# The first counting loop before the statistics of x, K and V high parts beside it, all V tiles behind the loops

### Which function is being tuned?

```python
xn = _layernorm(x, axis=-1)                       # x: 625 x 512
# graph part, three layers: sums over the 10,625 edges
msg = h[src]
s = jax.ops.segment_sum(msg, dst, num_segments=N_NODES)
cnt = jax.ops.segment_sum(jnp.ones((src.shape[0], 1), h.dtype), dst, num_segments=N_NODES)
h = prelu(layer_norm(residual + (s / jnp.maximum(cnt, 1.0)) @ Wl.T + bl + h @ Wr.T))
# linear attention with normalised rows
qkv = rmsnorm(xn) @ w_qkv                         # K, V and Q are 625 x 512 each
k = softmax(k over nodes); q = softmax(q over channels); context = k @ v; out = context @ q
x = x + graph + rmsnorm(out @ w_out + b_out)
# 128 experts, each with a 512 x 512 weight: most of the time
out = jnp.einsum('btn,btd,nde->bte', attn, x, value_weight)
x = x + out @ out_W.T + out_b
```

### Which lines change?

- The first counting loop, on TensorE and VectorE, moves ahead of the statistics of x and of the turning of x. The second loop moves to behind the first two turned tiles, where the first was, and each later loop moves up one place between the K jobs.
- ACT takes one square root of a constant early, then makes the high parts of K's and of V's weights, then copies the first block's counts, all in front of the square roots of the variances.
- VectorE takes the low part of the first block's counts between the statistics and the reciprocal of their roots.
- POOL makes the low part of V's weights in one instruction after the second loop, not in two halves after the second and the third.
- The five V tiles run one after another behind the last K job.

```diff
 gpsimd:
             pool.wait_ge(counted, 1)
             split_stage(stage_k)
-            pool.wait_ge(stage_hi, stage_v + 1)
-            for half in range(2):
-                at = slice(HALF * half, HALF * half + HALF)
-                hi, lo = split_w[stage_v]
-                pool.wait_ge(counted, 2 + half)
-                ins = pool.tensor_tensor(lo[:, at, :], raw[stage_v][:, at, :], hi[:, at, :].bitcast(F32),
-                                         ALU.subtract)
-            ins.then_inc(stage_split, 1)
+            pool.wait_ge(counted, 2)
+            split_stage(stage_v)
 scalar:
             act.wait_ge(eps_ready, 1)
+            act.activation(root_eps[:, :], ln_eps[:, :], ACT.Sqrt)
+            split_stage(stage_k)
+            split_stage(stage_v)
+            adj_hi_of(0)
             act.wait_ge(var_ready, T)
...
             xr_hi(0, 2)
-            split_stage(stage_k)
-            adj_hi_of(0)
             xr_hi(2, 2)
             xr_hi(4, 1)
+            adj_hi_of(1)
             for i in range(T):
                 act.activation(h[:, i, :], h[:, i, :], ACT.Identity, scale=ln_rstd[:, i:i + 1],
                                bias=xr_apply[:, 1, i:i + 1]).then_inc(xn_ready, 1)
-            split_stage(stage_v)
             act.wait_ge(mem_loaded, 32)
-            adj_hi_of(1)
+            adj_hi_of(2)
             k_exp_of(0)
-            adj_hi_of(2)
+            adj_hi_of(3)
             k_exp_of(1)
-            adj_hi_of(3)
+            adj_hi_of(4)
             k_exp_of(2)
+            k_exp_of(3)
             split_stage(stage_q)
             hi_of(("v", 0), v_r[0][:, 0, :], bank("v", 0)[0:TP, :])
-            adj_hi_of(4)
-            k_exp_of(3)
 vector:
+            onehot_loop(0)
             dve.wait_ge(x_loaded, 32)
             for i in range(T):
                 x_stats(i)
+            adj_lo_of(0)
             ln_rstd_of(0, T - 1)
...
-            onehot_loop(0)
+            onehot_loop(1)
             xr_lo(0, 2)
-            adj_lo_of(0)
             xr_lo(2, 2)
             xr_lo(4, 1)
-            onehot_loop(1)
+            adj_lo_of(1)
+            onehot_loop(2)
             dve.wait_ge(mem_loaded, 32)
             k_max_of(0)
-            adj_lo_of(1)
-            onehot_loop(2)
+            adj_lo_of(2)
+            onehot_loop(3)
             k_sum_of(0)
             k_max_of(1)
-            adj_lo_of(2)
-            onehot_loop(3)
+            adj_lo_of(3)
+            onehot_loop(4)
             k_sum_of(1)
             k_max_of(2)
-            adj_lo_of(3)
-            onehot_loop(4)
+            adj_lo_of(4)
             k_sum_of(2)
             k_max_of(3)
-            adj_lo_of(4)
 tensor:
+            count_block(0)
             turn_xr(0)
             turn_xr(1)
-            count_block(0)
+            count_block(1)
             for i in range(2, T):
                 turn_xr(i)
             pe.wait_ge(stage_split, stage_k + 1)
             k_job(0)
-            count_block(1)
+            count_block(2)
             k_job(1)
-            count_block(2)
+            count_block(3)
             k_job(2)
-            count_block(3)
+            count_block(4)
             k_job(3)
             pe.wait_ge(stage_split, stage_v + 1)
             pe.wait_ge(adj_split, 4)
-            project(("v", 0), 0, stage_v, xr_c)
-            count_block(4)
-            for i in range(1, T):
+            for i in range(T):
                 project(("v", i), i, stage_v, xr_c)
```

More of the change, by code:

```diff
@@ L269, in gps_kernel @@
         ln_eps = sb("ln_eps", [TP, 1])
+        root_eps = sb("root_eps", [TP, 1])
         a_col = sb("a_col", [128, 1])
@@ L1029, in _ @@
             dve.tensor_copy(bounds[:, :, :], bounds_f[:, :, :]).then_inc(bank_free, 1)
[L1031 to L1044, removed]
             dve.wait_ge(bank_free, after("range", 1))
@@ L1090, in _ @@
             onehot_loop(0)
+            dve.wait_ge(x_loaded, 32)
+            for i in range(T):
+                x_stats(i)
+            adj_lo_of(0)
+            ln_rstd_of(0, T - 1)
+            dve.wait_ge(xr_norm_ready, 1)
+            link(dve.scalar_tensor_tensor(out=xr_norm[:, 1, :], in0=xr_norm[:, 0, :], scalar=1.0 / ROOT_D,
+                                          in1=ln_rstd[:, 0:T], op0=ALU.mult, op1=ALU.mult))
+            link(dve.tensor_scalar(xr_norm[:, 1, :], xr_norm[:, 1, :], RMS_EPS / ROOT_D, None, ALU.max))
+            link(dve.reciprocal(xr_apply[:, 0, :], xr_norm[:, 1, :]))
+            link(dve.scalar_tensor_tensor(out=xr_apply[:, 1, :], in0=mean_var[:, 0:T, 0], scalar=-1.0,
+                                          in1=ln_rstd[:, 0:T], op0=ALU.mult, op1=ALU.mult))
+            dve.tensor_tensor(xr_apply[:, 2, :], xr_apply[:, 0, :], ln_rstd[:, 0:T], ALU.mult)
+            dve.tensor_tensor(xr_apply[:, 3, :], xr_apply[:, 0, :], xr_apply[:, 1, :], ALU.mult)\
+               .then_inc(xr_scale_ready, 1)
+            onehot_loop(1)
             xr_lo(0, 2)
-            adj_lo_of(0)
             xr_lo(2, 2)
             xr_lo(4, 1)
-            onehot_loop(1)
+            adj_lo_of(1)
+            onehot_loop(2)
             dve.wait_ge(mem_loaded, 32)
             k_max_of(0)
-            adj_lo_of(1)
-            onehot_loop(2)
+            adj_lo_of(2)
+            onehot_loop(3)
             k_sum_of(0)
             k_max_of(1)
-            adj_lo_of(2)
-            onehot_loop(3)
+            adj_lo_of(3)
+            onehot_loop(4)
             k_sum_of(1)
             k_max_of(2)
-            adj_lo_of(3)
-            onehot_loop(4)
+            adj_lo_of(4)
             k_sum_of(2)
             k_max_of(3)
-            adj_lo_of(4)
             dve.wait_ge(adj_split, T)
```

### Where does the old version spend its time?

The page is one execution under the profiler, slowest core; times in us unless marked ns, Lnnn a source line. Parts: engine busy times, 40 slices in busy tenths (PEclk is TensorE's granted clock), DMA queues, the critical chain, the costliest instruction groups (busy, mean ns, idle before and its releaser), DMA issues.

```text
span 1951.9 us, 28998 instructions
## 1 busy us (share of the span) xinstructions
PE 1901.1 (97%) x8749; PEld 1532.1 (78%) x8749; DVE 1583.6 (81%) x2090; ACT 587.9 (30%) x670; POOL 727.2 (37%) x329
## 2 busy tenths in 40 slices
PE   5999988999999999999999999999999999999998
PEld 5988777777777777777777777777777777777777
DVE  6855777988888888888888888888888888888886
ACT  3242335223323232232332222332323223233221
POOL 1125545433333333333333333333333333333330
PEclk9989999999999999999999999999999999999999
DMA  4111211222222222222222222222222222222211
GB/s 148 44 30 62 81 44 43 86 85 77 86 86 84 78 85 86 86 86 86 86 78 84 80 81 85 77 86 86 85 77 85 86 86 86 86 86 78 83 58 44
DMA packets 46805, 153.46 MB, mean 79 GB/s; under 512 B 5384, under 2 KB 5509, under 8 KB 46396
## 3 DMA queue, kind: packets, MB, share of 16 engines
q1 hardware_dynamic: 46780, 153.13, 24.3%
HBM read 151.83 MB, written 1.28 MB: 78 GB/s over the span
## 4 chain that ended last, share of the span: by engine, by line
PE 93%; DVE 4%; DMA 1%; issue 1%; ACT 1%; POOL 0%; SPq 0%; DVEq 0%; ACTq 0%
PE psum L1406 29%; PE psum L1405 29%; PE psum L1407 29%; PE psum L1466 2%; PE psum L1615 2%; DMA xm<-x 1%; PE psum L1427 1%; DMA h<-x 0%; DVE bn L978 0%; DVE attn L1304 0%; DVE h L1250 0%; DVE h L1253 0%; DVE r_lo L953 0%; DVE h L988 0%; POOL w_lo L582 0%
## 5 line engine op out<-in xcount | busy, mean ns | idle before, releaser
L1355 DVE SCALAR_TENSOR_TENSOR h<-psum,attn,h 125x512 f32<-125x512 f32 x819 | 606.1, 747 | 230.6 <-PE psum L1407 227.8
L1405 PE MATMUL psum<-w_hi,r_hi 128*125 128x512 f32 x1626 | 644.2, 396 | 6.8 <-DVE h L1322 4.5
L1406 PE MATMUL psum<-w_hi,r_lo 128*125 128x512 f32 x1626 | 645.6, 397 | 0.0
L1407 PE MATMUL psum<-w_lo,r_hi 128*125 128x512 f32 x1626 | 644.0, 396 | 0.0
L661 POOL TENSOR_TENSOR t_all<-raw 128x1024 f32<-128x1024 f32 x126 | 306.2, 2430 | 798.6 <-DVE unit_lo L953 676.6
L1405 PEld LDWEIGHTS psum<-w_hi,r_hi 128*125 128x125 f32 x1626 | 303.8, 187 | 86.1 <-issue 4.9
L1406 PEld LDWEIGHTS psum<-w_hi,r_lo 128*125 128x125 f32 x1626 | 302.7, 186 | 76.0
L1407 PEld LDWEIGHTS psum<-w_lo,r_hi 128*125 128x125 f32 x1626 | 302.2, 186 | 76.3
L1406 PE MATMUL psum<-unit_hi,r_lo 128*125 128x512 f32 x882 | 350.5, 397 | 0.0
L1405 PE MATMUL psum<-unit_hi,r_hi 128*125 128x512 f32 x882 | 349.7, 396 | 0.0
L1407 PE MATMUL psum<-unit_lo,r_hi 128*125 128x512 f32 x882 | 348.6, 395 | 0.0
(11 more groups left out here) (197 smaller groups left out, 1230.0 us busy)
## 6 DMA issues: line engine op xcount, KB each, us to landing
raw<-L_ffn_value_weight SPq DMA_DIRECT2D x252, 512.0 KB, 3.7
raw<-L_mix_w_qkv SPq DMA_DIRECT2D x3, 1024.0 KB, 10.6
raw<-L_gnn_Wr_t SPq DMA_DIRECT2D x3, 1024.0 KB, 9.9
raw<-L_gnn_Wl_t SPq DMA_DIRECT2D x3, 1024.0 KB, 6.3
raw<-L_ffn_value_weight SPq DMA_DIRECT2D x2, 1024.0 KB, 4.8
xm<-x SPq DMA_DIRECT2D x1, 1250.0 KB
out<-xm SPq DMA_DIRECT2D x5, 250.0 KB
h<-x SPq DMA_DIRECT2D x1, 1120.0 KB
```

What stands on the lines that cost most here:

```text
L1355: dve.scalar_tensor_tensor(out=h[:, t, :], in0=bank_at(PAIR_BANK[name])[0:TP, :], scalar=weight(p, kind, t), in1=h[:, t, :], op0=ALU.mult, ...
L1405: pe.matmul(dest, lhs[0], rhs[0], start=start, stop=False, **more)
L1406: pe.matmul(dest, lhs[1], rhs[0], start=False, stop=False, **more)
L1407: return pe.matmul(dest, lhs[0], rhs[1], start=False, stop=stop, **more)
```

### How fast was the old version?

| | us |
|---|---|
| median of three runs | 1953.78 (1953.23 to 1954.39) |
| the profiled execution, its own time | 1954.02 |
| span of its trace | 1951.9 |
| TensorE busy in the span | 1901.1 (97%) |
| VectorE busy in the span | 1583.6 (81%) |
| bounds of the counting loops cast to integers (line 1029) | from 5.89, for 0.16 |
| x landed, first statistics begin (line 978) | 10.92 |

### What was expected?

The core mostly waits for x until 10.92 us, then TensorE and VectorE are hardly idle together. A gain of 4.5 us at the first K job, less 0.5 for the V tile, nets 4.0: 1949.8 us, range 1946 to 1953.6.

### Did it help?

The edit hardly moved the run time (-0.15%).

| | before | after |
|---|---|---|
| median of 20 runs, us | 1953.82 | 1949.47 |
| lowest to highest | 1949.70 to 1958.31 | 1946.96 to 1954.11 |
| span of the trace | 1951.9 | 1945.9 |
| TensorE busy, share of the span | 1901.1 (97%) | 1901.4 (98%) |

The ratio of the times, after to before, is 0.9985, with a 95% interval of 0.9979 to 0.9992: the kernel became faster by 2.9 us (1.6 to 4.1).

A forecast was written before the change was run, and what follows sets the result against it.

The forecast's parts named there:

- The case that was held likeliest: Whole kernel: faster by over 0.2%, chance 0.50, against 0.42 for within 0.2% and 0.08 for slower.
- What is taken out ahead of the K jobs shifts the rest: From the first turned tile on, TensorE and VectorE hardly idle together, so time removed earlier should shift everything, expert loop included.
- The first loop runs from 7.5 to 16.2 us: During the wait for x: bounds are there at about 6 us; VectorE needs 8.5 us, ending near 16.2.
- From the statistics to the first normalised tile 6.3 us: Behind the first loop: 6.3 us against 7.15 before, without the table load but with the counts' low part.
- The second loop ends near 35 us: Behind the first tile and two turned tiles: ends near 35 us, as TensorE starts slow after its pause.
- the low parts of x hold the first K job 4.4 us longer: Ahead of the first K job: x's later low parts start behind the second loop, about 4.4 us before it.
- 1.9 us later than forecast: First normalised tile: forecast from about 22.6 us, 4.5 us later than in the kernel before.
- not 44.3: End of the first K job: near 44.3 us, same work done at 48.83 before, a gain of 4.5 us.
- The V tile between the loops hid about 1 us, of which 0.5 were charged: K job and loop: 13.5 us with a V tile, 11.9 without; tile 2.8 us, hiding about 1, 0.5 charged.
- The other side, 1956 us, if V's weight lands late: ACT, ahead of the roots: a late V weight, with slow TensorE after pauses, eats the gain; no separate chance given.

### Why was the prediction right, and where its steps missed?

**The main cause of the outcome.** While x was being loaded the core had almost nothing to do, and the first counting loop needs nothing of x: it runs there now. With the new order of the loops, but the high parts of K's and V's weights put back to their old places, the kernel was still faster (ratio to the kernel before 0.9968, 0.9957 to 0.9980), and the work up to the V tiles was done 4.0 us earlier than before; in the old order, with K's weights made early, the ratio was 0.9998 (0.9988 to 1.0009) and that point came 0.6 us earlier. Both kernels took the square root of a constant early, so the early load of its table is not the cause either. In the changed kernel it came 3.83 us earlier (94.70 against 98.53 us), and 4.1 in a second trace. The 2.9 us (1.6 to 4.1) that were timed are this shift, or a little less. The forecast was a gain of 4.0 us and a time of 1949.8 us; the time measured is 1949.47 us, and by the ratio the 4.0 us lie near the upper end of the interval. The case that was held likeliest, faster by over 0.2%, is not the one the ratio shows: it is 0.15%. That the time came so close is in part luck, as errors of the steps below cancelled.

**What is taken out ahead of the K jobs shifts the rest.** Held, as a mean, within the interval. Behind the V tiles the two traces of the same changed kernel differed by 1.7 us over the next 220 us, so a pair of traces tells the shift itself, and only many runs tell the time. The granted clock stood at 0.95 over that stretch in the kernel before and in both traces after, but its low stretches lay at other places. That these places make the 1.7 us is likely and was not shown.

**The first loop runs from 7.5 to 16.2 us.** It ran from 8.75 to 17.39. Between the bounds and TensorE's first product of the loop lie 1.67 us in which it waits for nothing that the profile shows and its program loads the bounds into registers; in the old order, behind the turning of x, only 0.28 us of such a wait were left. Then come 0.80 us of products of zeros that clear the counts, and VectorE starts behind them. The start was mis-sized by 1.2 us. (The forecast's own parts, a start at 7.5 and 8.55 us of building, give 16.05 and not 16.2.)

**From the statistics to the first normalised tile 6.3 us.** This step failed: it was 7.15 us again (and 6.54 in a second trace). The table load was gone from the chain, as forecast, but a new wait of 1.07 us had come in: one small VectorE operation with two inputs in SBUF (the on-chip memory) stood until GpSimd's instruction for K's low part ended. With that instruction put behind the second loop the operation took 0.16 us, and the step 6.08 us. In the second trace of the changed kernel GpSimd ended at 22.59 us, and the operation took 0.62 us and ended at 22.61. The Trainium skill, in SBUF — State Buffer, sections "Who interferes with whom" and "Summary: rules for kernel authors", states that a VectorE instruction with two SBUF inputs contends with a GpSimd instruction that reads SBUF, and that the one that comes second waits for the whole of the other. This case's traces agree: 1.23 us against 0.16, with the end at 23.60 us where GpSimd's end was at 23.59, while an operation shortly ahead of it, with one input in PSUM (the memory that TensorE writes), ran beside GpSimd in its usual 0.81 us.

**The second loop ends near 35 us, and the low parts of x hold the first K job 4.4 us longer.** Both held: 35.57 us, and 4.37 us to the job's start. That it is the low parts of x which hold the job is read from the program and from four traces, in which it began 1.73 to 1.74 us after VectorE began the low parts of x's third and fourth tiles. Although the first tile came 1.9 us later than forecast, the loop behind it ended only 0.6 us later: 11.0 us passed between the two moments, where the forecast had 12.4 and the kernel before had 13.6. The loop's first product came 3.7 us behind the first tile and not 4.7, and from there the loop took 7.4 us and not 8.9, with two of its groups (one group of products for each chunk of edges) at the lower clock, where there had been six. The job ended at 45.04 us, not 44.3, so the gain at this point was 3.8 us and not 4.5.

**The V tile between the loops hid about 1 us, of which 0.5 were charged.** The tile's worth was right: with one V tile back ahead of the last loop the work up to the V tiles was done 0.89 us earlier. What was missed is that the new order pays it back at another place: the third loop now follows the first K job, and VectorE begins to build for it 3.5 us ahead of its start (41.56 against 45.04 us), where it began 1.2 us ahead before (51.20 against 52.37); the loop takes 7.2 us where it took 8.1. The job need not be long for that: shortened by 1.36 us, with products of zeros in the wait ahead of it, it left the loop at 7.2 us. Net nothing was given back: the 0.5 us that were charged for nothing and the 0.7 us that were missing of the gain at the first K job cancelled to 0.2.

**The other side, 1956 us, if V's weight lands late.** It did not: V's high part began at 16.57 us, 0.75 us of waiting, and was done before the first block's counts were there.

### What carries over to other kernels?

A stretch in which every engine waits for a load is the place for work that needs none of that load, but its worth is what the rest of the chain comes earlier, not the work's own length: here 8.6 us of loop were moved and 3.8 us were gained, because what depends on the load now waits for VectorE. Ask of every instruction that is moved what runs beside it at its new place: a GpSimd pass that waits for nothing now can stop a VectorE operation on the chain. And compare two traces at the first point where both have done the same work; differences further on can be one execution's own.

### What did the runs show of the hardware?

**TensorE's clock ahead of the first K job.** After a wait of 2.85 us the first K job took 5.10 us in the changed kernel; its products of 378 columns came every 0.31 us, and every 0.17 us once the clock had risen. Kept busy with products of zeros in that wait, TensorE stayed at the higher of its two levels, 2.4 GHz, and the job took 3.74 us. The program alone does not fix the moment of the rise: in two traces of the changed kernel the groups of the first loop, which begin at 9.36 us in both, went from 0.64 to 0.34 us at 15.28 and at 12.72 us, and with GpSimd's low part of K put behind the second loop the first K job stayed slow until 44.9 us, which took back the whole 1.1 us that had been won ahead of it. The Trainium skill, in TensorE: Matmul & The Clock Gate, section "What's actually happening", names the two levels of 1.2 and 2.4 GHz and says that the point of the rise varies from run to run, by about 500 ns to either side. The traces agree that there are two levels, one about half of the other (0.31 and 0.17 us for the same product), and that the point varies; the two rises above lie 2.6 us apart, so here it varied by more than that figure.

**The clock also fell where TensorE was recorded as busy.** In the kernel before and in the second trace of the changed kernel the granted clock fell to 0.50 among the 128-column products of the attention's context, and TensorE was recorded as busy all through the windows ahead. (The record models the ends of products, so it does not show how full the engine was.) The columns are the window, its length, the busy time of PE, PEld, DVE, ACT and POOL, the granted clock, the DMA engines' share and GB/s. Windows of the kernel before:

```profile
112.00:116.00 4.00, 4.00 (x34) 3.73 (x32) 3.48 (x10) 0.63 (x1) 1.96 (x2) 1.00 0.00 0
116.00:120.00 4.00, 4.00 (x28) 3.62 (x28) 0.16 (x1) 0.00 (x0) 1.18 (x2) 0.86 0.00 0
120.00:124.00 4.00, 4.00 (x19) 3.66 (x19) 0.79 (x2) 0.00 (x0) 0.00 (x0) 0.50 0.00 0
```

Windows of the changed kernel's second trace:

```profile
112.00:116.00 4.00, 4.00 (x30) 3.62 (x28) 0.01 (x1) 0.00 (x0) 1.04 (x1) 0.91 0.00 0
116.00:120.00 4.00, 4.00 (x18) 3.66 (x18) 0.84 (x2) 0.46 (x1) 0.00 (x0) 0.50 0.00 0
```

The first trace of the changed kernel had no such fall there; its clock fell behind a stretch with pauses: from 124 to 128 us TensorE was busy for 2.11 us, and from 128 to 132 us the granted clock was 0.54. What makes the clock fall in the busy stretch was not tested.

**The record of the granted clock misses the first stretch.** It reads 1.00 from 8 to 15 us in both traces of the changed kernel, where groups of the first loop take 0.64 us and not 0.34. In that first stretch the clock has to be read from the lengths of the products.
